# Softmax denominators of a mixture-of-experts dispatch: inverting one row of sums on VectorE in place of turning it into columns

## Chip, cores and metric

The kernel runs on one core of one Trainium2 chip. The metric is device time in microseconds of one execution, as the median of several. Three runs of the kernel before gave 928.19, 928.59 and 930.34 us; the median is 928.59 us.

## What is computed

The program is a block of four stages with residual sums: a state-space layer, a soft mixture of experts, a linear attention and the same mixture of experts again. The change lies in the mixture of experts, whose first half, the dispatch, is this part of the reference (both times it runs with the same weights):

```python
logits = jnp.einsum('bnd,esd->bnes', x, se)
dispatch = jax.nn.softmax(logits, axis=1)      # over the 2048 tokens n
slots = jnp.einsum('bnd,bnes->besd', x, dispatch)
gate = jax.nn.gelu(jnp.einsum('besd,edf->besf', slots, Wg) + bg[None, :, None, :], approximate=False)
```

So for each of 2 sequences and 1024 slots the exponentials of 2048 tokens are summed, once plainly (the denominator) and once weighted with the 127 stored features of each token (the numerator).

## The kernel before

A dispatch works through four phases (line 587): 2 sequences by 2 halves of 512 slots. A phase has 16 steps `n`, one for each tile of 128 tokens. In a step TensorE (PE) makes the logits of a later tile (`logit`, three f16 products into a bank L), ScalarE (ACT) takes their exponential twice (f16 high part `eh`, and f32), VectorE (DVE) or, each third step, GpSimd (POOL) makes the f16 low part `el`, and PE adds the tile into the phase's sums (`collect`, three f16 products into bank A, line 701 the one that needs `el`). Beside this PE and DVE work out the largest logits for the next phase: `max_logit` (line 671) and `peak` (line 778). In the fourth phase there is no next one, so these two are absent.

Feature 0 of each token is the constant 16 (`UNIT`), so row 0 of the 128 x 512 sums is 16 times the denominators, and rows 1 to 127 are the numerators. When a phase is summed, its tail runs in the middle of the next phase, spread over steps 3 to 11 of it:

- `keep` (line 857, ACT): the sums are copied from bank A to `agg`.
- `total` (line 704, PE, step 3): four f32 products with column 0 of the identity turn row 0 of `agg` into a 128 x 4 tile.
- `inverse` (line 790, DVE, step 4): the reciprocal of that 128 x 4 tile.
- `spread_inverse` (line 711, PE, step 5): four f32 products of 128 columns give a 128 x 512 tile whose rows all hold the inverses.
- `weigh` (line 795, DVE, step 6): `agg` times that tile, into `scaled`.
- `fold` (line 718, PE, step 7), then `slots_high` (ACT) and `slots_lower` (DVE) in step 11: the weights of the layer norm are multiplied in and the result becomes the slots `sT`.

The order on each engine is the order in which the code is written; nothing is rescheduled. An engine runs its own list in order, and semaphores tie the lists together. `RING` and `BANKS` are 4 and `LEAD` is 3, so PE makes logits three steps ahead.

The tail of the fourth phase runs among the first pairs of experts (`between`, line 760, and lines 830 to 833): `total` at pair -1, `spread_inverse` at 0, `fold` at 1. There DVE runs `inverse` ahead of `hidden` (line 542) of the first pair, which PE's `down` (lines 72 to 74, into bank M) needs by way of ACT and POOL.

One dispatch has four tails, the program two dispatches: eight tails, of which four stand in a second or third phase, two in a fourth phase and two among the experts.

Of the kernel before, what the change touches and what calls it, by code (L numbers as in the profile page):

```python
# [10 lines left out]
P = 128  # L11
BATCH, SEQ, DM = 2, 2048, 128
TILES = SEQ // P
# [557 lines left out]
def moe_dispatch(nc, c, name, xh, xT, sT, eo):  # L571
# [5 lines left out]
    with ExitStack() as ctx:  # L577
        def sem(what):
            return nc.alloc_semaphore(f"{name}_{what}")

        def sb(what, shape, dt=F32):
            return ctx.enter_context(nc.sbuf_tensor(f"{name}_{what}", shape, dt))

        def pb(what):
            return ctx.enter_context(nc.psum_tensor(f"{name}_{what}", [P, 512], F32))

        PHASES = [(b, h) for h in range(2) for b in range(BATCH)]
        NP = len(PHASES)
        STEPS = NP * TILES
        RING, BANKS, LEAD, CHUNKS = 4, 4, 3, 4  # L590
# [2 lines left out]
        e32 = sb("e32", [P, 2, 512])  # L593
        mx, nmx = sb("mx", [P, CHUNKS, CHUNKS]), sb("nmx", [P, CHUNKS])
        agg, scaled = sb("agg", [P, 512]), sb("scaled", [P, 512])
        inv = sb("inv", [P, CHUNKS])
        LB = [pb(f"L{i}") for i in range(BANKS)]
        MB = [pb(f"M{i}") for i in range(2)]
        AG = [pb(f"A{i}") for i in range(2)]
# [1 line left out]
        low_dve, low_pool, summed = sem("low_dve"), sem("low_pool"), sem("summed")  # L601
        max_logits, maxed, peak_ready, turned, row_ready = (
            sem("max_logits"), sem("maxed"), sem("peak_ready"), sem("turned"), sem("row_ready"))
        agg_ready, totals, inv_ready, spread, scaled_ready = (
            sem("agg_ready"), sem("totals"), sem("inv_ready"), sem("spread"), sem("scaled_ready"))
        slots_out, slots_hi, slots_low = sem("slots_out"), sem("slots_hi"), sem("slots_low")
        ones_ready = sem("ones_ready")
        tokens = Tokens(nc, c, ctx, f"{name}_tok", xh, xT)
# [36 lines left out]
        @block.tensor  # L645
        def _(pe):
            def logit(n):
                p, t = n // TILES, n % TILES
                b, h = PHASES[p]
                bank = LB[n % BANKS]  # L650
                if n < BANKS:
                    pe.wait_ge(tokens.xT_ready, tokens.HALF)
                else:
                    wait_bank_read(pe, n - BANKS)
                if t == 0:
                    pe.wait_ge(row_ready, p + 1)
                    pe.wait_ge(tokens.xT_ready, (b + 1) * tokens.HALF)
                tok, sl = slice(b * SEQ + t * P, b * SEQ + (t + 1) * P), slice(h * 512, (h + 1) * 512)
                nc.tensor.matmul(bank[:, :], xT[:, 0, tok], c.seD[:, b, sl], start=True, stop=False)  # L659
                nc.tensor.matmul(bank[:, :], xT[:, 0, tok], c.selD[:, sl], start=False, stop=False)  # L660
                nc.tensor.matmul(bank[:, :], xT[:, 1, tok], c.seD[:, b, sl], start=False, stop=True).then_inc(logits, 1)  # L661

            def max_logit(p, k):
                b, h = PHASES[p]
                i, c4, j = OPS * p + k, k // CHUNKS, k % CHUNKS
                if k % CHUNKS == 0:
                    pe.wait_ge(tokens.xT_hi, b * tokens.HALF + c4 + 1)
                wait(pe, maxed, i - 1)
                if k < 2:
                    wait(pe, row_ready, p)  # L670
                nc.tensor.matmul(MB[i % 2][:, :], c.seZ[:, (CHUNKS * h + j) * P:(CHUNKS * h + j + 1) * P],  # L671
                                 xT[:, 0, tokens.cols(b * tokens.HALF + c4)], start=True, stop=True).then_inc(max_logits, 1)

            def keep_busy(times):

                for _ in range(times):
                    nc.tensor.matmul(AG[1][:, 0:2 * P], c.seh[:, 0:P], c.seh[:, 0:2 * P], start=True, stop=True)

            def turn(p):
                pe.wait_ge(peak_ready, p + 1)  # L680
                for j in range(CHUNKS):
                    last = nc.tensor.matmul(MB[0][0:1, j * P:(j + 1) * P], nmx[:, j:j + 1], c.ident[:, :],
                                            start=True, stop=True)
                last.then_inc(turned, 1)

            def collect(n):
                p, t = n // TILES, n % TILES
                b, h = PHASES[p]
                out, r = AG[p % 2], n % RING
                if t == 0:  # L690
                    wait(pe, slots_low, p - 1)
                if t % tokens.G == 0 and h == 0:
                    pe.wait_ge(tokens.xh_ready, b * tokens.HALF + t // tokens.G + 1)
                if p == 1 and t == 0:
                    pe.wait_ge(tokens.xT_ready, tokens.NG)
                pe.wait_ge(exp_hi, n + 1)
                tile = b * TILES + t
                nc.tensor.matmul(out[:, :], xh[:, tile, 0, :], eh[:, r, :], start=(t == 0), stop=False)
                nc.tensor.matmul(out[:, :], xh[:, tile, 1, :], eh[:, r, :], start=False, stop=False)
                wait_low(pe, n)  # L700
                nc.tensor.matmul(out[:, :], xh[:, tile, 0, :], el[:, r, :], start=False, stop=(t == TILES - 1))\  # L701
                    .then_inc(summed, 1)

            def total(p):
                pe.wait_ge(agg_ready, p + 1)
                for j in range(CHUNKS):
                    last = nc.tensor.matmul(AG[p % 2][:, j:j + 1], agg[:, j * P:(j + 1) * P], c.ident[:, 0:1],
                                            start=True, stop=True)
                last.then_inc(totals, 1)

            def spread_inverse(p):
                pe.wait_ge(inv_ready, p + 1)
                for j in range(CHUNKS):
                    last = nc.tensor.matmul(AG[p % 2][:, j * P:(j + 1) * P], inv[:, j:j + 1].broadcast_to([P, P]),
                                            c.ident[:, :], start=True, stop=True)
                last.then_inc(spread, 1)

            def fold(p):
                pe.wait_ge(scaled_ready, p + 1)
                nc.tensor.matmul(AG[p % 2][:, :], c.V[:, :], scaled[:, :], start=True, stop=True).then_inc(slots_out, 1)  # L720

            pe.wait_ge(tokens.zero, 1)
            for g in range(tokens.HALF):
                tokens.transpose(pe, g, LB[g])
            for k in range(OPS):
                max_logit(0, k)
                keep_busy(2)
            turn(0)
            keep_busy(4)
            for n in range(-LEAD, STEPS):  # L730
                if n + LEAD < STEPS:
                    logit(n + LEAD)
                if n < 0:
                    continue
                for c4 in range(CHUNKS):
                    if n == group_step(c4):
                        wait(pe, tokens.xT_ready, tokens.HALF + c4 if c4 else 0)
                        tokens.transpose(pe, tokens.HALF + c4, AG[1])
                for p, k in max_ops(n):
                    max_logit(p, k)  # L740
                p = n // TILES + 1
                if p < NP and n == turn_step(p):
                    turn(p)
                if p >= 2 and n % TILES == 3:
                    total(p - 2)
                if p >= 2 and n % TILES == 5:
                    spread_inverse(p - 2)
                if p >= 2 and n % TILES == 7:
                    fold(p - 2)
                collect(n)  # L750
            def slots_ready(pe, j):
                if j % CHUNKS == 0:
                    pe.wait_ge(slots_low, 2 if j < CHUNKS else NP)

            def banks_free(pe, j):
                if j < 2:
                    for n in (STEPS - 4 + 2 * j, STEPS - 3 + 2 * j):
                        wait_bank_read(pe, n)

            def between(j):  # L760
                def piece():
                    if -1 <= j <= 1:
                        (total, spread_inverse, fold)[j + 1](NP - 1)
                    if j == 1:
                        pe.wait_ge(slots_low, NP - 1)
                    if j == 2:
                        pe.wait_ge(slots_low, NP)
                return piece

            for j in range(-1, SB + 1):  # L770
                experts.on_tensor(pe, j, slots_ready, banks_free, between(j))

        @block.vector
        def _(dve):
# [13 lines left out]
                    .then_inc(low_dve, 1)  # L788

            def inverse(p):  # L790
                dve.wait_ge(totals, p + 1)
                wait(dve, spread, p)
                nc.vector.reciprocal(inv[:, :], AG[p % 2][:, 0:CHUNKS]).then_inc(inv_ready, 1)

            def weigh(p):
                dve.wait_ge(spread, p + 1)
# [18 lines left out]
            for n in range(STEPS):  # L815
# [7 lines left out]
                p = n // TILES + 1  # L823
# [1287 lines left out]
```

## Time and profile before

| what | value |
|---|---|
| median of three runs | 928.59 us |
| the profiled execution, its own time | 929.27 us |
| its span from first to last instruction | 927.6 us |
| PE busy | 826.8 us (89%) |
| DVE busy | 652.1 us (70%) |
| ACT busy | 600.4 us (65%) |
| POOL busy | 444.5 us (48%) |
| mean granted clock of TensorE | 0.959 |

The profile is one execution, taken by the hardware. PE is the matmul side of TensorE, PEld its weight loads. A matmul's length in a row runs over its pipelined end, so the step from one start to the next tells what it costs. The granted clock is 1.00 at 2.4 GHz and 0.50 at 1.2 GHz. An f32 product is recorded as two passes, so four such products read as x8. An arrow in brackets names whom an engine waited for just before.

### The profile page before, as it was taken

To read this page: it belongs to the slowest core of one execution; us is meant where nothing else is said; L and a number is where in the kernel's file an instruction comes from. 1 tells how busy PE (TensorE), PEld (TensorE's weight loads), DVE (VectorE), ACT (ScalarE), POOL (GpSimd) and SP (SyncE) were. 2 spreads that over 40 slices of the span, in tenths; PEclk is the share of its full clock that TensorE was granted. 3 is DMA by queue.
4 is the path that set the end of the run, shared out by engine and by line. 5 is a ranking of instruction groups with operands and counts; after the bars stand their busy time and mean duration, and the time that the engine had idled before them with its cause. 6 is when DMAs were issued, how large, how long until landed. Compare 5 with 4: busy or idle time off the path is not lost. (4 is left out here: it accounts for less than half of the span.)

```text
span 927.6 us, 17978 instructions
## 1 busy us (share of the span) xinstructions
PE 826.8 (89%) x5811; PEld 535.5 (58%) x5811; DVE 652.1 (70%) x1573; ACT 600.4 (65%) x1318; POOL 444.5 (48%) x371
## 2 busy tenths in 40 slices
PE   2759999998689999889998699998689999889998
PEld 2537777776334445846666366665334445846666
DVE  5746777676666663778886399999666663777775
ACT  2757666774257667858887545553357767758887
POOL 2128888887762212412222498988662212412222
PEclk9769999999799999999999799999799999999999
DMA  5010111111000000000000000000000000000000
GB/s 150 1 34 19 49 38 34 34 35 34 0 1 1 1 1 0 3 1 2 2 2 1 1 1 0 0 0 0 1 1 1 1 1 1 2 1 24 24 19 29
DMA packets 18557, 12.74 MB, mean 14 GB/s; under 512 B 3204, under 2 KB 17976, under 8 KB 18488
## 3 DMA queue, kind: packets, MB, share of 16 engines
q1 hardware_dynamic: 15784, 9.23, 3.5%
q0 software_dynamic: 544, 2.10, 0.8%
q8 instruction: 39, 0.64, 0.3%
q10 hardware_dynamic: 2160, 0.53, 0.3%
q14 instruction: 30, 0.25, 0.1%
HBM read 9.76 MB, written 2.10 MB: 13 GB/s over the span
## 5 line engine op out<-in xcount | busy, mean ns | idle before, releaser
L1160 POOL TENSOR_TENSOR moe_comb_el<-moe_comb_e,moe_comb_eh 128x512 f16<-128x512 f32 x42 | 48.6, 1156 | 166.8 <-ACT moe_comb_e L1142 166.8
L896 POOL TENSOR_TENSOR moe_disp_el<-moe_disp_e,moe_disp_eh 128x512 f16<-128x512 f32 x42 | 48.5, 1154 | 152.7 <-ACT moe_disp_e L849 152.7
L778 DVE TENSOR_REDUCE moe_disp_mx<-moe_disp_M 128x1 f32<-128x512 f32 x128 | 83.2, 685 | 37.9 <-PE moe_disp_M L671 37.9
L1138 ACT ACTIVATE moe_comb_eh<-moe_comb_L,sc 128x512 f16<-128x512 f32 x128 | 87.9, 687 | 22.7 <-PE moe_comb_L L1025 21.3
L1079 DVE TENSOR_REDUCE moe_comb_mx<-moe_comb_M 128x1 f32<-128x512 f32 x128 | 85.9, 684 | 19.0 <-PE moe_comb_M L998 18.8
L846 ACT ACTIVATE moe_disp_eh<-moe_disp_L 128x512 f16<-128x512 f32 x128 | 76.4, 597 | 28.9 <-PE moe_disp_L L661 28.2
L787 DVE TENSOR_TENSOR moe_disp_el<-moe_disp_L,moe_disp_eh 128x512 f16<-128x512 f32 x86 | 58.5, 684 | 38.6 <-ACT moe_disp_L L852 38.6
L1038 PE MATMUL moe_comb_O<-moe_eo,moe_comb_eh 128*128 128x129 f16 x512 | 85.4, 221 | 0.0
L1040 PE MATMUL moe_comb_O<-moe_eo,moe_comb_eh 128*128 128x128 f16 x512 | 85.2, 218 | 0.0
L1951 POOL TENSOR_TENSOR att_kv<-att_qk,att_vx 128x1152 f32<-128x1152 f32 x32 | 69.5, 2172 | 22.1 <-DVE att_qk L1978 19.7
L1875 PE MATMUL att_CUM<-att_kv,upto 128*128 128x360 f32 (+1 forms) x192 | 79.3, 508 | 0.8 <-POOL att_kv L1951 0.3
L1088 DVE TENSOR_TENSOR moe_comb_el<-moe_comb_L,moe_comb_eh 128x512 f16<-128x512 f32 x86 | 59.1, 688 | 28.0 <-ACT moe_comb_L L1146 27.8
L1046 PE MATMUL moe_comb_O<-moe_eo,moe_comb_el 128*128 128x129 f16 x512 | 71.1, 220 | 0.9 <-POOL moe_comb_el L1160 0.7
L1146 ACT ACTIVATE moe_comb_L<-moe_comb_L,sc 128x512 f32<-128x512 f32 x86 | 56.9, 662 | 2.8
L1040 PEld LDWEIGHTS moe_comb_O<-moe_eo,moe_comb_eh 128*128 128x128 f16 x512 | 50.1, 98 | 14.6
L1038 PEld LDWEIGHTS moe_comb_O<-moe_eo,moe_comb_eh 128*128 128x128 f16 x512 | 49.8, 97 | 13.2
L998 PE MATMUL moe_comb_M<-seh,moe_xT 128*128 128x512 f16 x128 | 50.5, 394 | 4.1 <-PEq L577 2.5
L701 PE MATMUL moe_disp_A<-moe_disp_el,moe_xh 128*128 128x512 f16 x128 | 48.6, 380 | 3.9 <-DVE moe_disp_el L787 3.7
L852 ACT ACTIVATE moe_disp_L<-moe_disp_L 128x512 f32<-128x512 f32 x86 | 50.1, 582 | 2.7
L659 PE MATMUL moe_disp_L<-seD,moe_xT 128*128 128x512 f16 x128 | 48.5, 379 | 1.8 <-DVE moe_xT L409 1.8
L1690 DVE SCALAR_TENSOR_TENSOR ssm_XB<-ssm_xs,convw,ssm_XB 128x256 f32<-128x256 f32 x96 | 42.1, 485 | 10.4 <-ACT ssm_XB L1526 9.3
L1599 POOL TENSOR_TENSOR ssm_pr<-ssm_dd,ssm_gm 128x1024 f32<-128x1024 f32 x16 | 37.8, 2365 | 24.2 <-DVE ssm_gm L1715 24.2
(336 smaller groups left out, 2465.4 us busy)
## 6 DMA issues: line engine op xcount, KB each, us to landing
x_res<-in_x_dram POOLq DMA_DIRECT2D x2, 1024.0 KB, 11.3
ssm_ew<-in_Wg SPq DMA_DIRECT2D x16, 128.0 KB, 2.0
ssm_ew<-in_Wu SPq DMA_DIRECT2D x16, 128.0 KB, 2.2
ssm_ew<-in_Wd SPq DMA_DIRECT2D x16, 128.0 KB, 2.3
out<-x_res SPq DMA_DIRECT2D x16, 128.0 KB, 1.8
se_nat<-in_slot_embeds ACTq DMA_DIRECT2D x1, 512.0 KB, 5.2
wp_nat<-in_in_proj_w SPq DMA_DIRECT2D x1, 384.0 KB
wout_nat<-in_out_proj_w SPq DMA_DIRECT2D x1, 128.0 KB
```

The source lines that it names most:

```text
L778: last = nc.vector.tensor_reduce(mx[:, j, c4:c4 + 1], MB[i % 2][:, :], AX.X, ALU.max).then_inc(maxed, 1)
L787: nc.vector.tensor_tensor(el[:, n % RING, :], LB[n % BANKS][:, :], eh[:, n % RING, :], ALU.subtract)\
L846: nc.scalar.activation(eh[:, n % RING, :], LB[n % BANKS][:, :], ACT.Exp).then_inc(exp_hi, 1)
L1038: nc.tensor.matmul(out, eh[:, r, tok], eo[:, b, k, DM:2 * DM + 1], start=(k == 0 and q == 0), stop=False, skip_group_check=True)
L1040: nc.tensor.matmul(out[:, 0:P], eh[:, r, tok], eo[:, b, k, 0:DM], start=False, stop=False, skip_group_check=True)
L1046: last = nc.tensor.matmul(bank[:, 2 * q * P:(2 * q + 1) * P + 1], el[:, r, tok], eo[:, b, k, DM:2 * DM + 1], start=False, stop=(k == SB - ...
L1079: nc.vector.tensor_reduce(mx[:, s, h:h + 1], MB[i % 2][:, :], AX.X, ALU.max).then_inc(maxed, 1)
L1088: nc.vector.tensor_tensor(el[:, n % RING, :], LB[n % BANKS][:, :], eh[:, n % RING, :], ALU.subtract)\
L1138: nc.scalar.activation(eh[:, n % RING, :], LB[n % BANKS][:, :], ACT.Exp, bias=c.sc[:, k:k + 1])\
L1146: nc.scalar.activation(LB[n % BANKS][:, :], LB[n % BANKS][:, :], ACT.Exp, bias=c.sc[:, k:k + 1])\
L1875: nc.tensor.matmul(CUM[n][:, 0:hi - lo], c.upto[:, :], kv[:, b, lo:hi], start=True, stop=True)\
L1951: nc.gpsimd.tensor_tensor(kv[:, b, :].rearrange("p (h e d) -> p h e d", h=AH, e=AE), k, v, ALU.mult)\
```

## The change

`total` and its semaphore go. `inverse` takes the reciprocal of row 0 of `agg`, 512 numbers on one partition, into `inv`, now 1 x 512, as soon as `agg` is there. `spread_inverse` is one f32 product of 512 columns over one row: a row of ones as weights, `inv` as the moving side. The steps at which `inverse` and `spread_inverse` stand are the same as before.

```diff
-        inv = sb("inv", [P, CHUNKS])
+        inv = sb("inv", [1, 512])
...
-            def total(p):
-                pe.wait_ge(agg_ready, p + 1)
-                for j in range(CHUNKS):
-                    last = nc.tensor.matmul(AG[p % 2][:, j:j + 1], agg[:, j * P:(j + 1) * P], c.ident[:, 0:1],
-                                            start=True, stop=True)
-                last.then_inc(totals, 1)
-
             def spread_inverse(p):
                 pe.wait_ge(inv_ready, p + 1)
-                for j in range(CHUNKS):
-                    last = nc.tensor.matmul(AG[p % 2][:, j * P:(j + 1) * P], inv[:, j:j + 1].broadcast_to([P, P]),
-                                            c.ident[:, :], start=True, stop=True)
-                last.then_inc(spread, 1)
+                nc.tensor.matmul(AG[p % 2][:, :], c.ones[0:1, :], inv[0:1, :], start=True, stop=True).then_inc(spread, 1)
...
-                if p >= 2 and n % TILES == 3:
-                    total(p - 2)
                 if p >= 2 and n % TILES == 5:
                     spread_inverse(p - 2)
...
-                    if -1 <= j <= 1:
-                        (total, spread_inverse, fold)[j + 1](NP - 1)
+                    if 0 <= j <= 1:
+                        (spread_inverse, fold)[j](NP - 1)
...
             def inverse(p):
-                dve.wait_ge(totals, p + 1)
+                dve.wait_ge(agg_ready, p + 1)
                 wait(dve, spread, p)
-                nc.vector.reciprocal(inv[:, :], AG[p % 2][:, 0:CHUNKS]).then_inc(inv_ready, 1)
+                nc.vector.reciprocal(inv[0:1, :], agg[0:1, :]).then_inc(inv_ready, 1)
```

On PE, in the second phase of a dispatch, from step 3 to step 5, the order before is this (bank A is where sums and tail meet, bank M the largest logits):

```order
L661 MATMUL moe_disp_L<-seD,moe_xT 128x512
L671 MATMUL moe_disp_M<-moe_xT,seZ 128x512
L707 MATMUL moe_disp_A<-ident,moe_disp_agg 128x1 x4
L698 MATMUL moe_disp_A<-moe_disp_eh,moe_xh 128x512
...
L671 MATMUL moe_disp_M<-moe_xT,seZ 128x512
L714 MATMUL moe_disp_A<-ident,moe_disp_inv 128x128 x4
L698 MATMUL moe_disp_A<-moe_disp_eh,moe_xh 128x512
```

and with the change:

```order
L661 MATMUL moe_disp_L<-seD,moe_xT 128x512
L671 MATMUL moe_disp_M<-moe_xT,seZ 128x512
L698 MATMUL moe_disp_A<-moe_disp_eh,moe_xh 128x512
...
L671 MATMUL moe_disp_M<-moe_xT,seZ 128x512
L706 MATMUL moe_disp_A<-moe_disp_inv,ones 128x512
L698 MATMUL moe_disp_A<-moe_disp_eh,moe_xh 128x512
```

The four products of `total` are gone and the four of the spread are one, at the same place ahead of `collect` of step 5. On DVE, at step 4 of the same phase, before:

```order
L787 TENSOR_TENSOR moe_disp_el<-moe_disp_L,moe_disp_eh 128x512
L778 TENSOR_REDUCE moe_disp_mx<-moe_disp_M 128x1 x3
L793 RECIPROCAL moe_disp_inv<-moe_disp_A 128x4
L787 TENSOR_TENSOR moe_disp_el<-moe_disp_L,moe_disp_eh 128x512
L778 TENSOR_REDUCE moe_disp_mx<-moe_disp_M 128x1
```

and with the change (the lines are counted in the changed file, 12 fewer):

```order
L775 TENSOR_TENSOR moe_disp_el<-moe_disp_L,moe_disp_eh 128x512
L766 TENSOR_REDUCE moe_disp_mx<-moe_disp_M 128x1 x3
L781 RECIPROCAL moe_disp_inv<-moe_disp_agg 1x512
L775 TENSOR_TENSOR moe_disp_el<-moe_disp_L,moe_disp_eh 128x512
L766 TENSOR_REDUCE moe_disp_mx<-moe_disp_M 128x1
```

The reciprocal keeps its place behind three `peak`s and ahead of the next `low` and `peak`; its operand is 1 x 512 instead of 128 x 4.

## Rows read from the trace of the kernel before

**Rows 1.** Busy time by stretch, second phase of dispatch 1 (start:end length, PE, PEld, DVE, ACT, POOL, PEclk, DMA).
```profile
300.00:320.00 20.00, 19.75 (x97) 9.16 (x96) 12.75 (x22) 12.15 (x23) 3.46 (x3) 1.00 0.00 0
```
**Rows 2.** Timeline of PE, dispatch 1, second phase: start, length, line, operation, tiles.
```profile
298.49 0.95 PE L707 MATMUL moe_disp_A<-ident,moe_disp_agg 128*128 128x1 f32 x8
299.30 0.38 PE L698 MATMUL moe_disp_A<-moe_disp_eh,moe_xh 128*128 128x512 f16 x1
...
302.53 1.07 PE L714 MATMUL moe_disp_A<-ident,moe_disp_inv 128*128 128x128 f32 x8
303.44 0.38 PE L698 MATMUL moe_disp_A<-moe_disp_eh,moe_xh 128*128 128x512 f16 x1
...
307.08 1.12 PE L720 MATMUL moe_disp_A<-moe_disp_scaled,V 128*128 128x512 f32 x2 [0.25 <-DVE moe_disp_scaled L797]
308.05 0.38 PE L698 MATMUL moe_disp_A<-moe_disp_eh,moe_xh 128*128 128x512 f16 x1
```
**Rows 3.** Timeline of DVE, the same stretch.
```profile
301.01 1.29 DVE L778 TENSOR_REDUCE moe_disp_mx<-moe_disp_M 128x1 f32<-128x512 f32 x2 [1.56 <-PE moe_disp_M L671]
302.21 0.17 DVE L793 RECIPROCAL moe_disp_inv<-moe_disp_A 128x4 f32<-128x4 f32 x1
302.30 0.66 DVE L787 TENSOR_TENSOR moe_disp_el<-moe_disp_L,moe_disp_eh 128x512 f16<-128x512 f32 x1
...
306.35 0.68 DVE L797 TENSOR_TENSOR moe_disp_scaled<-moe_disp_agg,moe_disp_A 128x512 f32<-128x512 f32 x1
```
**Rows 4.** Groups by line and form, DVE: every length of reciprocal from 16 columns.
```profile
L2011 DVE RECIPROCAL att_rden<-att_den 128x16 f32<-128x16 f32 x32 | 7.9, 246 | 0.0
...
L1264 DVE RECIPROCAL ssm_in_rc<-ssm_in_up 128x128 f32<-128x128 f32 x1 | 1.0, 952 | 0.0
L290 DVE RECIPROCAL moe_disp_tok_y<-moe_disp_tok_sd 128x32 f32<-128x32 f32 x2 | 0.7, 352 | 0.6 <-ACT moe_disp_tok_sd L331 0.6
L290 DVE RECIPROCAL ssm_rows_y<-ssm_rows_sd 128x64 f32<-128x64 f32 x1 | 0.6, 553 | 0.3 <-ACT ssm_rows_sd L331 0.3
```
**Rows 5.** Lines 250 and 251 alone (duration ns min/median/max): 128 partitions and one.
```profile
L250 DVE TENSOR_SCALAR W<-ident,gcol x1: 279/279/279, 18.0 to 18.0; 128x128 f32<-128x128 f32 x1
...
L251 DVE TENSOR_SCALAR W<-ones,gcol x1: 274/274/274, 18.3 to 18.3; 1x127 f32<-1x127 f32 x1
```
**Rows 6.** Timeline of DVE and PE, dispatch 1, fourth phase.
```profile
353.33 0.69 DVE L787 TENSOR_TENSOR moe_disp_el<-moe_disp_L,moe_disp_eh 128x512 f16<-128x512 f32 x1 [0.92 <-ACT moe_disp_L L852]
...
357.25 1.05 PE L714 MATMUL moe_disp_A<-ident,moe_disp_inv 128*128 128x128 f32 x8
358.14 0.38 PE L698 MATMUL moe_disp_A<-moe_disp_eh,moe_xh 128*128 128x512 f16 x1
```
**Rows 7.** Timeline of ACT, DVE and PE, the change to the experts.
```profile
370.85 0.59 ACT L857 COPY moe_disp_agg<-moe_disp_A 128x512 f32<-128x512 f32 x1 [1.38 <-PE moe_disp_A L701]
...
373.41 1.13 DVE L542 SCALAR_TENSOR_TENSOR moe_disp_exp_hid<-moe_disp_L,buT,moe_disp_exp_gate 128x128 f32<-128x128 f32 x4 [0.19 <-ACT moe_disp_exp_gate L499]
...
374.19 1.11 PE L714 MATMUL moe_disp_A<-ident,moe_disp_inv 128*128 128x128 f32 x8
375.32 0.23 PE L72 MATMUL moe_disp_M<-moe_disp_exp_hh,ewh 128*128 128x128 f16 x1
...
382.09 0.41 PE L476 MATMUL moe_disp_A<-ident,moe_disp_exp_oT 128*128 128x128 f32 x2 [1.15 <-DVE moe_disp_exp_oT L552]
```
**Rows 8.** PE after two stands (idle before it in brackets), then stretches with the granted clock.
```profile
234.14 2.07 PE L1503 MATMUL ssm_YB<-woutT,ssm_gt 128*128 128x128 f32 x8 [2.45 <-POOL ssm_gt L1624]
...
264.69 0.39 PE L701 MATMUL moe_disp_A<-moe_disp_el,moe_xh 128*128 128x512 f16 x1 [1.57 <-DVE moe_disp_el L787]
...
398.00:400.00 2.00, 1.92 (x8) 0.89 (x7) 1.73 (x4) 0.00 (x0) 0.32 (x1) 0.50 0.00 0
400.00:402.00 2.00, 2.00 (x11) 1.05 (x8) 1.68 (x3) 0.00 (x0) 0.00 (x0) 0.64 0.00 0
262.00:266.00 4.00, 2.43 (x15) 1.15 (x14) 1.91 (x4) 2.66 (x5) 1.74 (x3) 1.00 0.00 0
...
234.00:238.00 4.00, 2.07 (x8) 1.78 (x8) 0.91 (x3) 0.00 (x0) 1.68 (x2) 0.52 0.00 0
```

More of the change, by code:

```diff
@@ L603, in moe_dispatch @@
             sem("max_logits"), sem("maxed"), sem("peak_ready"), sem("turned"), sem("row_ready"))
-        agg_ready, totals, inv_ready, spread, scaled_ready = (
-            sem("agg_ready"), sem("totals"), sem("inv_ready"), sem("spread"), sem("scaled_ready"))
+        agg_ready, inv_ready, spread, scaled_ready = (
+            sem("agg_ready"), sem("inv_ready"), sem("spread"), sem("scaled_ready"))
         slots_out, slots_hi, slots_low = sem("slots_out"), sem("slots_hi"), sem("slots_low")
```

## The prediction

> **What bounds the kernel now.** I read first the busy time by stretch, to see which engine sets the pace where the change acts, then the timelines of PE and DVE there, then the groups by form for prices, and last the granted clock. In the stretch that holds a tail, PE is busy for 19.75 of 20 us, at a clock of 1.00, while DVE is busy for 12.75 and ACT for 12.15 [rows 1]. So PE is the bound: its products follow each other without a gap, and whatever holds PE up is added to the time, because no other engine has been holding it up by as much. The reader is to see in the timeline of PE that the tail's products stand in line with the phase's own [rows 2], and in that of DVE that the reciprocal stands behind largest-logit rows that PE releases [rows 3].
>
> **What goes.** The four products of `total` take PE from 298.49 to 299.30, 0.81 us [rows 2]. There are eight of them. In the six tails inside a phase this is PE time and a gain; among the experts it is worth nothing, since PE has to wait there for DVE anyway (below).
>
> **The spread.** Before, four f32 products of 128 columns, 302.53 to 303.44, 0.91 us [rows 2]. Now one of 512 columns. Rows of before show no product over one row of weights. The nearest in columns and type is `fold`, f32 and 512 columns: 307.08 to 308.05, 0.97 us [rows 2]. The far end below is an f16 product of 512 columns, 0.38 us long at most [rows 2]; above, 0.97 twice over, if the clock were at 1.2 GHz. I take 0.97, as type and columns agree: a loss of 0.06 per tail, and that is in the sums below.
>
> **The reciprocal.** Before 0.17 us for 4 columns [rows 3]. Now one of 512 columns on one partition. The four lengths seen are 246 ns for 16 columns, 352 for 32, 553 for 64 and 952 for 128 [rows 4]. From 64 to 128 that is (952 - 553) / 64 = 6.23 ns for each column, and from 32 to 64 6.28, so it is a straight line, about six times a plain row: `weigh` does 512 columns in 0.68 us [rows 3]. Carried on: 952 + 384 x 6.23 = 3345 ns, an estimate of 3.35 us. That only one of 128 partitions works makes it no cheaper: the same operation on 128 and on one partition took 279 and 274 ns [rows 5]. The ends are 0.68 us, if the row went at the pace of a plain one, and 952 / 128 x 512 = 3.81 us, if the mean price of the 128-column row held.
>
> **Second and third phase: four tails.** The row stands in line: behind it on DVE wait the next `low` (which PE's `collect` of step 5 needs) and the next `peak`, and on PE the spread waits for it, with all of steps 5 and later behind. Replayed from the rows: without `total` PE is 0.81 us earlier, so it reaches the spread at 302.53 - 0.81 = 301.72 [rows 2]. The `peak`s ahead of the reciprocal wait for PE and come 0.81 earlier too, so the reciprocal starts at 302.21 - 0.81 = 301.40 [rows 3] and ends at 304.75. From DVE's end to PE's start it takes 0.05 us (`weigh` ends at 306.35 + 0.68 = 307.03 and `fold` starts at 307.08, [rows 2, 3]). So the spread starts at 304.80, PE has stood for 3.08 us, and `collect` follows 0.97 later at 305.77 in place of 303.44 [rows 2]: **2.33 us more**. `low` of step 5, released at 304.75, takes 0.66 [rows 3] and is there by 305.4, ahead of PE's need: no second stand. The 0.25 us that `fold` waits [rows 2] stays, as it hangs on `peak`s that PE releases. This pattern stands four times: 4 x 2.33 = 9.3 us.
>
> **Fourth phase: two tails.** Without `peak`s DVE is far ahead. The `low` of step 4 starts at 353.33 and the next instruction can start 0.60 later (two rows of `peak` merged take 1.29, and 302.21 - 301.01 = 1.20 is two steps, [rows 3, 6]). So the reciprocal runs from 353.93 to 357.28, the spread starts at 357.33 and `collect` at 358.30, in place of 358.14 [rows 6]: PE was 0.81 ahead, stands for 0.9, and loses **0.16 us**. Twice: 0.3 us.
>
> **Among the experts: two tails.** `agg` is there at 370.85 + 0.59 = 371.44, so the reciprocal runs from 371.47 to 374.82. `hidden`, which started at 373.41 [rows 7], is queued behind it and starts at about 374.74 (a DVE row starts some 0.08 before the one ahead ends: 302.21 + 0.17 against 302.30, [rows 3]): 1.33 us later. From there the casts of ACT, the low parts of POOL and PE's `down` at 375.32 [rows 7] follow one from another and all move by 1.33. Nothing later takes it back: the next stand of PE, 1.15 us before 382.09, is itself at the end of a chain through DVE [rows 7]. Twice: 2.7 us.
>
> **The clock.** A stand of 3.08 us is new to these stretches. Before, PE stood for 2.45 us before 234.14, and the clock of the stretch after was 0.52, the level of 1.2 GHz; it stood for 1.57 us before 264.69, and the clock stayed at 1.00 [rows 8]. So 3.08 us is past the longest that was tolerated here and past one that was not, though there PE had been less busy around it. What one fall costs is seen at 398: the two stretches of 2 us had 0.50 and 0.64 while PE was busy, so 1.00 + 0.72 = 1.72 us of full clock was lost [rows 8]. In a bound stretch that is added to the time. Part of a fall can lie in the stand itself, and `fold`'s 0.25 is then hidden, so I put a fall at 1.6 and count three in the four stands: 4.8 us. The ends are none and four of 1.72, 0 to 6.9 us. The stand of 1.5 us and more before the experts' spread may add to it; I leave it to the range.
>
> **Sum.** 9.3 + 0.3 + 2.7 + 4.8 = 17.1 us. Against the profiled execution's own 929.27 us that makes 946.4; it lies 0.68 above the median of 928.59, so I predict **945.7 us**, 1.8% slower. A measurement of this kernel can tell about 0.3%, 2.8 us, from no change.
>
> **The rivals.**
>
> - *The clock holds.* The work around each stand is dense, where the fall at 234 came in a thinner stretch [rows 8]. Then 928.6 + 12.3 = 940.9 us. Against it: 3.08 is a quarter longer than the stand that brought the clock down. 15%.
> - *A plain row: faster.* Were the reciprocal of 512 columns as quick as `weigh`, 0.68 us, it would end at 302.08, the spread start at 302.13 and `collect` at 303.10, 0.34 earlier; in the fourth phase nothing would be waited for and 0.81 - 0.08 = 0.73 be gained (0.97 in place of 358.14 - 357.25 = 0.89, [rows 6]); among the experts nothing changes. 4 x 0.34 + 2 x 0.73 = 2.8 us, or 925.8 us. This decides below about 1.4 us: there 4 x (1.4 - 1.02) makes up for the fourth phase's 1.5. For it: operand and result now lie in the same memory and one partition alone works. Against it: a straight line over four lengths, all of them at 6.2 to 6.6 ns a column [rows 4]. 5%. By the Trainium skill, VectorE: DVE Perf Modes, its section "The TRN2 errata", an operation from and to SBUF takes 58 cycles and one for each element; no reciprocal here follows that, as 128 columns took 952 ns [rows 4].
> - *A dearer row.* If the mean price of the 128-column row held, 3.81 us, each of the eight tails would be 0.46 us longer: 3.7 us, 949.4 us. Against it: each step between the four lengths costs less than that mean of 7.4 ns [rows 4]. 5%. 
>
> **How the numbers follow.** The forecast, a row of about 3.35 us and a clock that falls at two to four stands, has 75%, with 943 to 949 as its own range. 940.9 has 15%, and the two cases on the row 5% each. The range of 939.5 to 950.5 takes in the clock that holds, four falls, and a part of the dearer row; it leaves out the plain row, and the dearer row with every fall of the clock. Faster by over 0.3%: 3%, half of the plain row's case, as 925.8 lies on that bound. Within 0.3%: 2%. Slower: 95%.
>
> **What would show it.** In the profile after, the reciprocal's row should read eight of 1 x 512 at about 3350 ns, PE should stand for 3.1 us ahead of the spread in the second and third phases, for 0.9 in the fourth, and `hidden` should start 3.3 us after `agg` is done. The granted clock should read under 1.00 right behind most of the four long stands. A row of under 1.4 us, or `low` and `peak` rows that overtake the reciprocal, would prove the prediction wrong; stands of 3 us with a clock of 1.00 throughout would strike out the 4.8 us.

## The result, and the profile after

The changed kernel took 949.24 us (median of 4 runs, 948.66 to 949.99), the kernel before 929.35 (4 runs, 928.19 to 930.34) beside it: a ratio of 1.0212, 95% interval 1.0196 to 1.0229. It is slower by 2.1%. The profiled execution took 949.99 us, with a span of 948.3 where before had 927.6: 20.7 us to be found.

Where they lie is read off one marker that both kernels have, the start of ACT's copy of the collected sums (`agg`) at the end of each phase. From copy to copy is a phase, and from the last copy of a dispatch to the first `eh` of the combining stage are the experts; `start` is all that lies ahead of the first copy, `between` what lies from that `eh` to the first copy of the second dispatch. Differences to before, in us:

```
                     start   2nd   3rd   4th  experts  between   2nd   3rd   4th  experts
before (length)     294.97 28.11 28.52 19.25    35.24   305.34 28.11 28.52 19.25    35.23
after                -0.05 +3.70 +5.20 +0.25    +1.23    +0.08 +3.90 +4.97 +0.25    +1.18
```

All of it, 20.7 us, lies in the eight tails: 10.39 in the first dispatch and 10.32 in the second. Nothing ahead of the first tail or between the dispatches moved.

**The row.** The groups by form of DVE in the changed kernel (busy us, mean ns of one, idle before), the new reciprocal and the lengths of [rows 4]:

```profile
L781 DVE RECIPROCAL moe_disp_inv<-moe_disp_agg 1x512 f32<-1x512 f32 x8 | 26.7, 3332 | 2.5 <-ACT moe_disp_agg L845 2.5
...
L1252 DVE RECIPROCAL ssm_in_rc<-ssm_in_up 128x128 f32<-128x128 f32 x1 | 1.0, 953 | 0.0
```

3332 ns, where the straight line over shorter rows gave 3345. From 128 columns to 512 it is (3332 - 953) / 384 = 6.20 ns a column, and one partition costs what 128 do: at equal length, 1 x 128 took 926 ns in a later run (e6_pieces) and 128 x 128 took 953 here.

**Second phase.** The timeline of PE in the changed kernel (start, length, line, tiles, idle before in brackets), the answer to [rows 2]; `collect` of step 3, the last product ahead of the stand (PE idle, waiting), the spread (L706), `collect` of step 5:

```profile
298.43 0.38 PE L698 MATMUL moe_disp_A<-moe_disp_eh,moe_xh 128*128 128x512 f16 x1
...
301.46 0.38 PE L671 MATMUL moe_disp_M<-moe_xT,seZ 128*128 128x512 f16 x1
304.73 1.12 PE L706 MATMUL moe_disp_A<-moe_disp_inv,ones 1*128 1x512 f32 x2 [2.90 <-DVE moe_disp_inv L781]
305.79 0.41 PE L698 MATMUL moe_disp_A<-moe_disp_eh,moe_xh 128*128 128x512 f16 x1
306.01 0.61 PE L699 MATMUL moe_disp_A<-moe_disp_eh,moe_xh 128*128 128x512 f16 x1
```

and of DVE, the answer to [rows 3]:

```profile
300.15 1.29 DVE L766 TENSOR_REDUCE moe_disp_mx<-moe_disp_M 128x1 f32<-128x512 f32 x2 [0.75 <-PE moe_disp_M L671]
301.35 3.33 DVE L781 RECIPROCAL moe_disp_inv<-moe_disp_agg 1x512 f32<-1x512 f32 x1
304.61 0.62 DVE L775 TENSOR_TENSOR moe_disp_el<-moe_disp_L,moe_disp_eh 128x512 f16<-128x512 f32 x1
305.15 0.67 DVE L766 TENSOR_REDUCE moe_disp_mx<-moe_disp_M 128x1 f32<-128x512 f32 x1
```

PE reaches `collect` of step 3 0.87 us earlier than before, 0.82 of it because `total` is gone; 0.05 it had gained ahead of the phase. Behind step 4's products it has nothing to do for 2.90 us, because the spread waits for the row. `collect` of step 5 starts at 305.79 instead of 303.44. The last row of the PE fence shows what comes next: a product that began 0.22 us after the one ahead now holds PE for 0.4 (306.01 to 306.41), so PE has fallen to half its pace.

**The clock behind the stands.** The 8 us from the end of each long stand in the changed kernel (start:end length, PE, PEld, DVE, ACT, POOL, PEclk, DMA): second and third phase of dispatch 1, then of dispatch 2.

```profile
304.73:312.73 8.00, 8.00 (x24) 2.99 (x25) 4.86 (x8) 2.85 (x5) 0.86 (x1) 0.79 0.00 0
336.76:344.76 8.00, 8.00 (x18) 2.86 (x19) 3.76 (x7) 1.49 (x3) 1.15 (x1) 0.57 0.00 1
...
731.67:739.67 8.00, 7.92 (x23) 2.86 (x24) 4.85 (x8) 2.85 (x5) 0.90 (x1) 0.79 0.01 2
763.90:771.90 8.00, 8.00 (x19) 2.86 (x20) 3.88 (x7) 1.70 (x4) 1.16 (x1) 0.60 0.00 0
```

PE is busy nearly all the time and the granted clock is 0.79, or 0.57 and 0.60. With levels of 0.5 and 1.00 only, a mean of 0.79 is 2 x 0.21 x 8 = 3.4 us at the low one, 0.57 is 6.9 us. The 0.60 makes 6.4 us, and 0.5 more lie inside the stand: from 763.00 to 763.90 the clock reads 0.73. Read in shorter stretches, both long falls last 6.8 us. So a fall came with each of the four stands, in the third phases for twice as long as in the second. Before, the same stretches had 1.00.

**Fourth phase and experts.** Timelines of the changed kernel, the answer to [rows 6]:

```profile
362.80 3.33 DVE L781 RECIPROCAL moe_disp_inv<-moe_disp_agg 1x512 f32<-1x512 f32 x1
...
366.18 1.12 PE L706 MATMUL moe_disp_A<-moe_disp_inv,ones 1*128 1x512 f32 x2 [0.72 <-DVE moe_disp_inv L781]
```

and to [rows 7]:

```profile
379.96 0.59 ACT L845 COPY moe_disp_agg<-moe_disp_A 128x512 f32<-128x512 f32 x1 [1.38 <-PE moe_disp_A L701]
...
380.58 3.34 DVE L781 RECIPROCAL moe_disp_inv<-moe_disp_agg 1x512 f32<-1x512 f32 x1 [1.27 <-ACT moe_disp_agg L845]
383.85 1.01 DVE L542 SCALAR_TENSOR_TENSOR moe_disp_exp_hid<-moe_disp_L,buT,moe_disp_exp_gate 128x128 f32<-128x128 f32 x4
...
385.65 0.23 PE L72 MATMUL moe_disp_M<-moe_disp_exp_hh,ewh 128*128 128x128 f16 x1 [0.56 <-POOL moe_disp_exp_hl L527]
```

`hidden` (L542) comes 383.85 - 379.96 = 3.89 us after `agg` starts, where it was 373.41 - 370.85 = 2.56: 1.33 later, and the stage ends 1.23 later.

### The profile page after: what moved, and what is told of

It reads as the page before. It is cut to its first block and busy times, and to the rows that moved or that the text cites. A ratio compares the mean times of both kernels' runs of the same rounds, so it can differ in the third digit from the quotient of the medians.

```text
span 948.3 us, 17754 instructions
## 1 busy us (share of the span) xinstructions
PE 831.5 (88%) x5699; PEld 525.3 (55%) x5699; DVE 676.9 (71%) x1573; ACT 600.6 (63%) x1318; POOL 444.6 (47%) x371
## 5 line engine op out<-in xcount | busy, mean ns | idle before, releaser
L671 PE MATMUL moe_disp_M<-moe_xT,seZ 128*128 128x512 f16 x128 | 47.7, 407 | 2.9 <-DVE moe_disp_mx L766 2.4
L698 PE MATMUL moe_disp_A<-moe_disp_eh,moe_xh 128*128 128x512 f16 x128 | 50.1, 391 | 0.0
```

## The experiments

All are variants of the changed kernel unless said otherwise. The table gives the differences to before by stage, as above, for their profiled executions; the sections draw on it.

```
                     start   2nd   3rd   4th  experts  between   2nd   3rd   4th  experts
e1_plain_row         -0.39 +0.27 -0.51 -0.54    -0.96    -0.17 +0.27 -0.50 -0.54    +2.44
e2_row_unused        +2.61 +2.36 +2.35 -0.00    +4.39    +0.49 +2.36 +2.35 -0.00    +3.54
e3_full_rows         +1.48 +3.62 +3.97 +0.15    +2.63    +0.43 +4.01 +2.32 +0.15    +1.19
e9_full_again        +2.99 +4.00 +2.32 +0.15    +2.67    +0.34 +4.01 +4.74 +0.15    +1.15
e4_fed               +0.91 +2.43 +2.41 +0.32    +2.17    -0.09 +2.42 +2.42 +0.32    +1.23
e10_fed_again        -0.37 +2.42 +2.42 +0.32    +4.44    +0.30 +2.42 +2.42 +0.32    +2.19
e7_fed_experts       +3.04 +2.42 +2.42 +0.32    +3.56    +0.29 +2.43 +2.41 +0.32    +1.27
e8_again             +0.81 +3.90 +4.96 +0.25    +1.18    -0.07 +3.91 +4.95 +0.26    +1.17
e6_pieces            -0.01 +2.08 -0.09 +0.09    +0.79    +0.42 +2.10 -0.09 +0.09    +0.80
```

The column "start" is code that none of them changes; it moves by up to 3 us from one execution to another, as the clock falls at other moments in the early stages. Differences of less than that between two medians say little; the columns of the phases repeat to 0.02 us from one dispatch to the other where the clock does not fall.

### A plain row in place of the reciprocal (e1_plain_row)

The row is multiplied by a constant, so this kernel leaves out the inversion.

```diff
-                nc.vector.reciprocal(inv[0:1, :], agg[0:1, :]).then_inc(inv_ready, 1)
+                nc.vector.tensor_scalar(inv[0:1, :], agg[0:1, :], 1e-8, None, ALU.mult).then_inc(inv_ready, 1)
```

> In place of the reciprocal, row 0 is multiplied by a constant on the same engine at the same place, so the inversion is left out and the slots are scaled wrongly; all else is as in the changed kernel. Theory (the length of the row is the whole cost): the row takes under 0.7 us, PE stands for under 0.5 us ahead of the spread in the second and third phases and not at all in the fourth, the clock stays at 1.00 from 300 us to the experts, and the time is 925 to 927 us, a little below the kernel before's 929. Rival (the product over one row of weights, or taking away the four small products, is dear by itself): the time stays above 929 us, and PE loses time at the spread although the row is short.

Measured: 929.52 us (10 runs), a ratio of 0.9997, interval 0.9986 to 1.0007. The 20 us are gone, so they hang on what one DVE instruction costs and on nothing else in the change. The gain that was expected, to 925 to 927 us, did not show. The group of the row, from the view of one tile in this kernel (duration min/median/max):

```profile
L781 DVE TENSOR_SCALAR moe_disp_inv<-moe_disp_agg x8: 403/410/1176, 301.0 to 784.8; 1x512 f32<-1x512 f32 x8
```

In six tails it took 0.4 us and in two, the second phases, 1.18. The timeline there:

```profile
300.75 1.16 POOL L884 TENSOR_TENSOR moe_disp_el<-moe_disp_e,moe_disp_eh 128x512 f16<-128x512 f32 x1 [3.37 <-ACT moe_disp_e L837]
...
301.01 1.18 DVE L781 TENSOR_SCALAR moe_disp_inv<-moe_disp_agg 1x512 f32<-1x512 f32 x1
...
302.24 1.12 PE L706 MATMUL moe_disp_A<-moe_disp_inv,ones 1*128 1x512 f32 x2 [0.75 <-DVE moe_disp_inv L781]
```

The row began while POOL's `low` ran (300.75 to 301.91) and ended 0.28 us after it; at 715.56 it was the same, and none of the six short rows had a POOL instruction beside it. So the second phases lost 0.27 where 0.34 was to be gained. By the Trainium skill, SBUF — State Buffer, "Who interferes with whom", a `tensor_scalar` can enter a mode of two ports, one pair of which VectorE shares with GpSimd, and the one that comes later is blocked until the other is done; the trace agrees, with 0.41 us alone and 1.18 behind POOL. The phases together gain 0.78 us a dispatch, 1.6 in all. The experts' columns, -0.96 and +2.44, are falls of the clock that came or stayed away. Why the median keeps none of the 1.6 is not shown.

### The kernel before, with a row that nobody waits for (e2_row_unused)

To before, one instruction is added behind the old reciprocal; its result is not read.

```diff
                 nc.vector.reciprocal(inv[:, :], AG[p % 2][:, 0:CHUNKS]).then_inc(inv_ready, 1)
+                nc.vector.reciprocal(unused[0:1, :], agg[0:1, :])
```

> The kernel before, with a 1 x 512 reciprocal added on VectorE right behind the 128 x 4 one, into a tile that nobody reads; the spread does not wait for it. Theory (VectorE's queue): what stands behind the row, low and peak, is late by itself. In the second and third phases collect's third product waits about 2.2 us for low, in the fourth phase nothing is lost, and among the experts hidden starts 3.0 us later: 4 x 2.35 + 2 x 3.0 = 15.4 us, 944.7 us, and up to 953 with falls of the clock. Rival (only PE's wait for the inverse costs, and the queue is caught up): nothing in the phases, 6 us among the experts, 935 us.

Measured: 948.74 us (4 runs), ratio 1.0202, interval 1.0185 to 1.0219, as slow as the change itself. The spread is not held up at all here; what is late is in the timelines of DVE and PE in this kernel:

```profile
304.91 3.31 DVE L795 RECIPROCAL moe_disp_unused<-moe_disp_agg 1x512 f32<-1x512 f32 x1
308.15 0.62 DVE L788 TENSOR_TENSOR moe_disp_el<-moe_disp_L,moe_disp_eh 128x512 f16<-128x512 f32 x1
```

```profile
305.14 1.06 PE L715 MATMUL moe_disp_A<-ident,moe_disp_inv 128*128 128x128 f32 x8
...
308.82 0.39 PE L702 MATMUL moe_disp_A<-moe_disp_el,moe_xh 128*128 128x512 f16 x1 [2.19 <-DVE moe_disp_el L788]
```

PE waits 2.19 us for `low`, which is queued behind the row. So the place on DVE alone costs +2.36 a tail, whoever needs the result. The second and third phases cost only that, since behind these stands of 2.2 us the clock did not fall (stretches as above, dispatch 1):

```profile
308.82:316.82 8.00, 7.75 (x33) 3.25 (x34) 6.31 (x11) 4.62 (x8) 1.16 (x1) 1.00 0.00 0
339.51:347.51 8.00, 7.75 (x33) 3.34 (x34) 5.88 (x10) 4.62 (x9) 1.16 (x1) 1.00 0.00 1
```

The kernel is still as slow as the change because it pays elsewhere: in the fourth phase it costs nothing, but the row stands ahead of `hidden` behind the old reciprocal, PE is idle 2.9 us among the experts, and the clock falls there (+4.39 and +3.54); 2.61 more lie ahead of the first tail in this profile, where nothing was changed. The forecast for this run, that the queue of DVE alone makes the loss, held.

### The spread over 128 rows, 127 of them zeros (e3_full_rows, e9_full_again)

This asks whether the low clock behind the third phases is longer because the spread uses one row of the array.

```diff
-        inv = sb("inv", [1, 512])
+        inv = sb("inv", [P, 512])
+            nc.vector.memset(inv[:, :], 0.0)
...
-                nc.tensor.matmul(AG[p % 2][:, :], c.ones[0:1, :], inv[0:1, :], start=True, stop=True).then_inc(spread, 1)
+                nc.tensor.matmul(AG[p % 2][:, :], c.ones[:, :], inv[:, :], start=True, stop=True).then_inc(spread, 1)
```

> The changed kernel, with the spread made over all 128 rows: inv is 128 x 512, zero but for row 0, and the weights are the full tile of ones. Theory (the clock comes back late in the third phase because a product over one row leaves TensorE nearly as idle as no product): the stands stay at 2.9 us, but the clock is at 0.50 for 3.4 us rather than 6.8 after the stands of the third phase, 1.7 us less each, 945.5 to 946.5 us. Rival (the rows of a product do not matter, only where the stands lie): the same clock records as the changed kernel, 949 us.

> The spread over 128 rows (127 of them zeros) once more, unchanged. Theory, that the one-row product keeps the clock low for longer: behind the third-phase stands the clock is back after about 3.4 us where the change with one row showed 6.8 twice in each of two profiles, so the third phase costs 4.0 us or less each time, where it cost 5.0 to 5.2; the stands stay at 2.90. Rival, that the first profile of this form differed by chance: 6.8 us and +5.0 behind at least one third-phase stand. The time: 945.5 to 947 by the theory, if no fall among the experts takes it back; 949 by the rival.

Measured: 949.35 us (4 runs, ratio 1.0212, interval 1.0195 to 1.0229) and 949.49 (4 runs, 1.0207, 1.0190 to 1.0225). The stretches behind the four long stands, first profile:

```profile
306.27:314.27 8.00, 8.00 (x25) 3.13 (x26) 4.85 (x8) 2.85 (x5) 0.97 (x1) 0.79 0.00 0
338.20:346.20 8.00, 7.75 (x23) 3.02 (x24) 4.75 (x8) 2.83 (x5) 1.16 (x1) 0.79 0.00 1
...
733.53:741.53 8.00, 7.75 (x23) 2.90 (x24) 4.76 (x8) 2.80 (x5) 0.97 (x1) 0.79 0.00 0
765.86:773.86 8.00, 7.75 (x31) 3.29 (x32) 5.48 (x10) 3.75 (x7) 1.16 (x1) 1.00 0.01 2
```

and second profile, the third phases alone:

```profile
340.11:348.11 8.00, 7.75 (x31) 3.28 (x32) 5.47 (x10) 3.74 (x7) 1.16 (x1) 1.00 0.00 1
...
766.06:774.06 8.00, 8.00 (x19) 2.96 (x20) 3.99 (x7) 1.94 (x4) 1.16 (x1) 0.63 0.00 0
```

The first profile seemed to bear the theory out, with 0.79 and 1.00 where one row gave 0.57 and 0.60. The second shows 1.00 and 0.63, so the long fall occurs with full rows too, and the theory as put down falls. That one row makes it likelier (four third phases of four with one row, one of four with full rows) stays open. Stands of the same 2.90 us are followed by no fall, a short one or a long one. They also price a fall: the third phase costs +2.32 with none, +3.97 with a short one and +4.74 with a long one. And they price the one row of the spread: over 128 rows it holds PE from 306.27 to 307.23, 0.96 us, where over one row it was 1.06, and the fourth phase costs +0.15 instead of +0.25. The time did not gain: where the third phase of dispatch 1 lost less, a fall among the experts followed (+2.63 and +2.67 instead of +1.2), and what e3 kept in dispatch 2 its profile had lost at the start (+1.48).

### TensorE kept busy in the stand (e4_fed, e10_fed_again, e7_fed_experts)

PE does throwaway products into the bank that the spread then overwrites, 13 each in the second and third phases and 4 in the fourth; e7 adds 6 ahead of the experts' spread, (13, 13, 4, 6).

```diff
             def spread_inverse(p):
+                pe.wait_ge(agg_ready, p + 1)
+                for _ in range((13, 13, 4, 0)[p]):
+                    nc.tensor.matmul(AG[p % 2][:, :], c.seh[:, 0:P], c.seh[:, 0:512], start=True, stop=True)
                 pe.wait_ge(inv_ready, p + 1)
```

> The changed kernel, with f16 products whose result is thrown away put ahead of the spread, into the bank that the spread then overwrites: 13 of 512 columns in the second and third phases (2.8 us at 2.4 GHz) and 4 in the fourth (0.86 us), after agg is there and before inv is waited for. Theory (some 8.5 us of the loss is the lower clock behind the four long stands, and the rest the stands): the clock stays at 1.00 through the phases, the spreads start no later than before, and the time is 940 to 942 us. Rival (the clock is no part of it, the stands and what is late behind them are the whole): 948 to 950 us.

> The products ahead of the spread once more, unchanged. Theory, that the clock's falls behind the stands cost 6 to 8 us and that the extra 3 us of the first run of this form came from falls in the early stages, which have nothing to do with the change: clock 1.00 in all phases again, shifts of +2.4 in the second and third phases, and a median of 941 to 945 us. Rival, that keeping TensorE busy in the stands brings other falls with it: falls behind the experts' stands in both dispatches, and 945 or more.

> The changed kernel, fed ahead of the spread as in the run with 13, 13 and 4 products whose result is thrown away, and with 6 more ahead of the spread among the experts (1.3 us at 2.4 GHz). Theory (the 3 us by which the fed kernel lies above 929.4 + 12.3 = 941.7 us come from falls of the clock behind the stand among the experts): no fall between 370 and 390 us, 941 to 943 us. Rival (that stand is no cause, the clock falls elsewhere and by chance): the same time as the fed kernel, 944 to 946 us.

Measured: 945.23 us (943.80 to 948.36, ratio 1.0178, interval 1.0152 to 1.0203), 946.17 (945.60 to 947.47, 1.0176, 1.0156 to 1.0195) and 944.29 (941.51 to 947.78, 1.0144, 1.0123 to 1.0165), 4 runs each. Of the second run of the form, the second phase of dispatch 1 by stretch and its PE timeline, then the 8 us behind the experts' stands of both dispatches:

```profile
300.00:320.00 20.00, 19.66 (x89) 8.28 (x87) 14.36 (x21) 9.75 (x19) 3.39 (x3) 1.00 0.00 0
...
379.75:387.75 8.00, 7.69 (x49) 5.42 (x50) 3.13 (x11) 3.20 (x10) 2.59 (x4) 0.57 0.00 0
...
806.12:814.12 8.00, 7.50 (x77) 6.06 (x77) 4.49 (x15) 4.58 (x15) 2.60 (x4) 0.79 0.01 2
```

```profile
301.36 2.97 PE L707 MATMUL moe_disp_A<-seh 128*128 128x512 f16 x13
304.42 1.12 PE L709 MATMUL moe_disp_A<-moe_disp_inv,ones 1*128 1x512 f32 x2
...
309.13 1.12 PE L713 MATMUL moe_disp_A<-moe_disp_scaled,V 128*128 128x512 f32 x2 [0.25 <-DVE moe_disp_scaled L788]
```

With the stand filled the clock is 1.00 in every phase, and the twelve second and third phases of the three profiles cost +2.41 to +2.43: this is the wait alone, without the clock. `fold` waits its 0.25 us again, which at the low clock is hidden. What the clock costs the changed kernel follows: (3.70 + 5.20 + 3.90 + 4.97) - 4 x 2.42 = 8.1 us, 1.3 and 1.5 for the short falls, 2.8 and 2.6 for the long ones. Not all of it comes back: the clock now falls behind the experts' stand of 1.46 us, in e10 in both dispatches, where the changed kernel's stand of 1.37 brought no fall (1.00 behind both). In e10 the experts cost 4.2 us more than in the changed kernel. The medians come down by 4.4 us, from 950.1 (mean of the two of the changed kernel) to 945.7 (mean of e4 and e10), about half of the 8.1. The first expectation of 940 to 942 missed by 3 us. The falls among the experts explain that for e10; the profiled execution of e4 is its fastest, 943.80, with one such fall, so for e4's median it is not shown. Of the theory put down for e10 the phases held and the median did not: its rival did. Filling the experts' stand too (e7) kept the clock up in dispatch 2 and not in dispatch 1, so its theory missed; its median lies where the rival put it, but its runs spread over 6 us, and it settles nothing.

### The changed kernel again (e8_again)

> The changed kernel once more, beside the others on the same chip. If the length of the low clock behind each stand hangs on where the stand happens to lie, the records of this execution differ from the first ones (0.50 for 3.4, 6.8, 3.4 and 6.8 us) while the stands are the same 2.90 us; if it hangs on the program alone, the records are the same. The time is 948 to 950 us by the second and 945 to 950 us by the first.

Measured: 950.93 us (948.92 to 953.00, 4 runs), ratio 1.0227, interval 1.0206 to 1.0247. Every stand repeats, and so do the four falls, with 0.79, 0.60, 0.79 and 0.61 in the 8 us behind them; the phases cost +3.90, +4.96, +0.25 and +1.18 where the first profile had +3.70, +5.20, +0.25 and +1.23. The median is above the 948 to 950 that was expected. The pattern short, long, short, long stands in both profiles of this program; of the other executions only the mean clock is known.

Why the third phase gets the long one is not settled, but the traces of the four profiles with a bare stand of 2.90 us show where the falls begin, read from the granted clock in stretches of 0.1 us. All five long falls began at the end of the stand or up to 0.9 us ahead of it, while PE still stood. Eight of the nine short ones began behind it, by up to 1.3 us. The ninth, with full rows in the third phase of e3's dispatch 1, began 0.04 us ahead of the end, much as the long one of the changed kernel's dispatch 1 with one row (0.01). This is what was seen together and not a shown cause.

### The row on GpSimd (e5_pool)

```diff
-                nc.vector.reciprocal(inv[0:1, :], agg[0:1, :]).then_inc(inv_ready, 1)
...
+                nc.gpsimd.tensor_tensor(inv[0:1, :], agg[0:1, :], minus[0:1, :], ALU.pow).then_inc(inv_ready, 1)
```

> The changed kernel, with row 0 inverted on GpSimd, as a power of -1 against a row of -1, after its low of step 3 or 4 and ahead of its next one; VectorE has no reciprocal left. Theory (the row costs because VectorE's queue and PE wait for it; an engine that is idle half of the time hides it): if GpSimd's row takes under 4 us, PE stands nowhere for it in the phases, and each of the six tails there saves 0.81 - 0.06 us: 924 to 926 us. Rival (a row of 512 columns on one partition is slow there too, beyond 4 us): PE stands for the rest of it and low comes late on GpSimd, 935 us or more.

Measured: 1570.75 us (5 runs), ratio 1.6901, interval 1.6878 to 1.6924. The group of the row on POOL in this kernel:

```profile
L884 POOL TENSOR_TENSOR moe_disp_inv<-moe_disp_agg,moe_disp_minus 1x512 f32<-1x512 f32 x8 | 657.2, 82144 | 5.4 <-ACT moe_disp_agg L839 5.4
```

The power takes 82 us for 512 numbers, 160 ns each, and 8 x 82 = 657 us accounts for the whole loss of 641 us against before. The rival held, that such a row is slow there too. Taking the row off DVE is a sound idea only for an engine that can invert; this run says nothing on DVE.

### The row in four pieces between DVE's other work (e6_pieces)

The row is inverted in pieces of 128 columns at steps 5, 7, 8 and 9, and the spread, `weigh` and `fold` move to steps 10, 11 and 12 (the slots to 15); among the experts the tail is that of before.

```diff
+            def piece(p, j):
+                cols = slice(j * P, (j + 1) * P)
...
+                last = nc.vector.reciprocal(row[0:1, cols], agg[0:1, cols])
...
-                if p >= 2 and n % TILES == 4:
-                    inverse(p - 2)
+                if p >= 2 and n % TILES in (5, 7, 8, 9):
+                    piece(p - 2, (5, 7, 8, 9).index(n % TILES))
```

> In the phases the row is inverted on VectorE in four pieces of 128 columns at steps 5, 7, 8 and 9, the spread by one product follows at step 10, weigh at 11, fold at 12 and the slots at 15; among the experts the tail is as in the kernel before (total, a 128 x 4 reciprocal, four products). Theory (what costs is one long row in VectorE's queue, not the 3.3 us as such): each piece takes 0.95 us, the lead of three steps covers it, PE does not stand, and six tails save up to 0.75 us each: 925 to 927 us. Rival (VectorE has no 0.95 us to spare in a step with largest logits): PE stands behind the pieces of steps 5 to 9, in the second and third phases above all, and the time is 929 to 935 us.

Measured: 936.76 us (935.45 to 938.52, 6 runs), ratio 1.0076, interval 1.0062 to 1.0090: better than the change by some 13 us, still slower than before. The group of the pieces, and PE in the second phase of dispatch 1:

```profile
L801 DVE RECIPROCAL moe_disp_row<-moe_disp_agg 1x128 f32<-1x128 f32 x24 | 22.1, 926 | 0.0
```

```profile
310.14 0.39 PE L701 MATMUL moe_disp_A<-moe_disp_el,moe_xh 128*128 128x512 f16 x1 [0.91 <-DVE moe_disp_el L788]
311.59 1.12 PE L714 MATMUL moe_disp_A<-moe_disp_row,ones 1*128 1x512 f32 x2 [0.20 <-DVE moe_disp_row L801]
```

Four pieces take 3.70 us of DVE in place of 3.33. In the third and fourth phases they fit and cost nothing (-0.09, +0.09). In the second, PE waits 0.91 and 0.20 us, and the clock behind it had fallen, as a stretch of 8 us from 310.14 reads 0.79: +2.08. Among the experts, whose tail is that of before, the one difference seen for the +0.79 is the clock: it reads 0.62 from 396 to 404 and 0.92 from 404 to 409, 6.9 us at the low level, where the fall at that place lasted 3.4 before [rows 8]. So a fall lasted twice as long in a stretch to which no stand was added. The rival, that the slack is too small in one phase, was nearer than the theory, and its price came out somewhat above what was put down.

No version is faster than before by what can be told: the best, the plain row, is no inversion and ties.

## Why the prediction was right or wrong

The forecast of a slower kernel held, and the 949.24 us lie within its range; the time was 3.5 us above the forecast of 945.7. Of these, 0.8 is the kernel before, whose median beside it was 929.35 and not 928.59; the loss itself was 19.9 us, and 20.7 between the two profiled executions, where 17.1 was forecast. Step by step:

- **The row: right.** 3332 ns against 3345. The line over four lengths carried on to four times the longest.
- **The stand and the loss per tail: right.** PE stood 2.90 us, where 3.08 was replayed, and with the clock kept up a tail costs +2.42 instead of +2.33. The 0.09 are the spread, whose product over one row holds PE for 305.79 - 304.73 = 1.06 us and not 0.97; over full rows it held PE for 0.96, and the tail cost +2.32.
- **Fourth phase and experts: right.** +0.25 for 0.16, with a stand of 0.72 for 0.9, and +1.2 for 1.33. Without the clock the parts make 4 x 2.42 + 2 x 0.25 + 1.23 + 1.18 = 12.6 us, predicted 12.3.
- **The clock: the term that was mis-sized.** It was put at three falls of 1.6 us, 4.8 in all, with 6.9 as the upper end. It is 8.1 us: a fall came with all four stands, and two of the falls last 6.8 us and cost 2.6 to 2.8 each. The price of a short one, 1.3 to 1.5, was about right. That a fall can last longer was left out: every fall was priced by the one at 398 [rows 8], though the fall at 234, of which rows 8 show the first 4 us, lasted some 13.6 us in the same trace, in a thin stretch. The difference, 3.3 us, is nearly all of the 3.6 by which the loss of the profiled execution passed the forecast; 0.3 are the waits.
- **The rival of a clock that holds** gave 940.9. Neither profiled execution of the changed kernel showed it; with the stand filled the phases did, at 945.7, and in e10 falls among the experts took 4.2 us back.
- **The rival of a plain row, 925.8,** would not have come true even at 0.4 us a row: e1 measures 929.52. It left out that such a row can be held up behind POOL, which took 1.2 of the 2.8 us it gave as a gain; what took the rest from the median is not shown.
- **The dearer row** was excluded by its first row of the profile.

The range held by luck as much as by its working. 949.24 lies 1.3 us under its top, and the second set of runs of the same kernel (e8_again) has its median at 950.93, above the top of 950.5: the upper end for the clock, 6.9 us, was too low.

## What to carry to other kernels

A reciprocal is priced by the length of its row and not by how many partitions hold data, so one that lies along a partition is better turned first, as it was here, so that its numbers lie across partitions: four columns on 128 partitions took 0.17 us where 512 on one took 3.33, and four small products to turn them cost 0.81 us. On an engine that is far from busy, ask what is queued behind the instruction, since in the second and third phases a row that nobody needed cost as much (+2.36) as one that all waited for (+2.42 without the clock). Where TensorE is the bound, price a new stand twice, once for itself and once for the clock behind it, and give that second price a wide end: in the changed kernel it was 1.3 to 2.8 us for a stand of 2.90, and with full rows it was nothing twice.

## What was not expected of the hardware

- Behind equal stands of 2.90 us the clock stayed up (2 of 16), fell for 3.4 us (9) or fell for 6.8 (5), while stands of 2.19 never brought it down (four in one profile). Among the experts 1.46 brought it down in three of four cases and 1.37 did not in the changed kernel, but did in dispatch 1 of both profiles with full rows. What decides is open.
- With the falls of the phases gone, falls came among the experts that the changed kernel did not have, and of the 8.1 us of lost clock the medians got back 4.4.
- A plain row of 512 columns took 1.18 us beside a GpSimd instruction and 0.41 alone, while the reciprocal, at 301.35 beside POOL's `low`, took its usual 3.33.
- GpSimd needs 82 us to raise 512 numbers to a power.
